# ScalarE's copy of a projection tile placed after a head's four exponentials

### Which function is being tuned?

```python
h = layernorm(x) * (1 + ca) + sa
q = apply_rope(h @ Wq.T); k = apply_rope(h @ Wk.T); v = h @ Wv.T
logits = where(causal, q @ k.T / sqrt(64), min)
attn = softmax(logits)
x = x + ga * ((attn @ v) @ Wo.T)
```

### What was edited?

Before, ScalarE did row tile 3, then the copy of the first projection tile that ends in the period, then row tiles 2, 0 and 1. Now it does the four row tiles one after another, and the copy after them. No instruction is added or taken away.

```diff
                 ended = [i for i in range(8, len(TILES)) if tile_period(i) == n]
                 if 0 <= n + 2 < HEADS:
-                    exps(n + 2, (3,))
+                    exps(n + 2, (3, 2, 0, 1))
                 for i in ended[:1]:
                     tile_out(i)
-                if 0 <= n + 2 < HEADS:
-                    exps(n + 2, (2, 0))
-                    exps(n + 2, (1,))
                 if n >= 1 and n % 2 == 1:
                     output_high(n // 2)
```

### Where does the old version spend its time?

The page is one execution under the profiler, slowest core; times in us unless marked ns, Lnnn a source line. Parts: engine busy times, 40 slices in busy tenths (PEclk is TensorE's granted clock), DMA queues, the critical chain, the costliest instruction groups (busy, mean ns, idle before and its releaser), DMA issues.

```text
span 501.5 us, 12249 instructions
## 1 busy us (share of the span) xinstructions
PE 448.0 (89%) x4504; PEld 315.2 (63%) x4504; DVE 365.1 (73%) x1020; ACT 350.7 (70%) x636; POOL 331.9 (66%) x256
## 2 busy tenths in 40 slices
PE   3776888999999999999998998998898897999985
PEld 3362566677777778776877776786764353564453
DVE  3587776888787878877887988898755749623645
ACT  3424889988888888888987979989625555623431
POOL 4125779996759976669999786744316456483573
PEclk9986999999999999999999999999999998999999
DMA  8146141666324457424346323381110000000001
GB/s 300 56 131 212 45 134 51 169 151 187 108 47 124 107 142 153 144 50 110 100 129 169 108 64 86 106 182 32 34 33 0 2 0 0 2 1 0 22 22 44
DMA packets 57277, 44.60 MB, mean 89 GB/s; under 512 B 36609, under 2 KB 48897, under 8 KB 57217
## 3 DMA queue, kind: packets, MB, share of 16 engines
q1 hardware_dynamic: 55728, 41.70, 31.2%
q10 hardware_dynamic: 1488, 2.10, 1.2%
HBM read 23.87 MB, written 11.53 MB: 71 GB/s over the span
## 4 chain that ended last, share of the span: by engine, by line
PE 41%; POOL 19%; issue 16%; ACT 13%; DVE 9%; DMA 2%; SPq 0%; POOLq 0%; ACTq 0%; DVEq 0%
PE ps L480 9%; PE ps L406 6%; PE ps L408 5%; PE ps L407 5%; POOL av_l L1475 5%; ACT prob L834 4%; PE ps L462 4%; PE ps L464 4%; POOL gsum L1536 3%; PE ps L500 2%; PE ps L504 2%; PE ps L502 2%; ACT ph L841 2%; POOL rot L1435 2%; POOL raw L1416 1%
## 5 line engine op out<-in xcount | busy, mean ns | idle before, releaser
L1158 DVE SCALAR_TENSOR_TENSOR pl<-ps,ph 128x512 f16<-128x512 f32 (+1 forms) x128 | 105.1, 821 | 42.7 <-ACT ph L841 40.0
L834 ACT ACTIVATE prob<-prob,least 128x512 f32<-128x512 f32 (+3 forms) x256 | 126.4, 555 | 0.0
L1150 DVE CUSTOM_DVE_ANT_0 prob<-ps,causal 128x512 f32<-128x512 f32 (+3 forms) x256 | 117.7, 484 | 8.5 <-PE ps L464 6.7
L841 ACT ACTIVATE ph<-ps 128x512 f16<-128x512 f32 (+1 forms) x128 | 85.5, 697 | 15.5 <-PE ps L480 13.9
L480 PE MATMUL ps<-ident,prob 128*128 128x128 f32 x640 | 87.3, 276 | 7.1 <-ACT prob L834 6.4
L462 PE MATMUL ps<-kT_h,qT 128*128 128x512 f16 (+3 forms) x256 | 76.7, 302 | 7.1 <-DMA qT<-spill 3.9
L480 PEld LDWEIGHTS ps<-ident,prob 128*128 128x128 f32 x640 | 68.1, 141 | 14.8 <-issue 8.0
L464 PE MATMUL ps<-kT_l,qT 128*128 128x512 f16 (+3 forms) x256 | 70.4, 302 | 0.0
L1440 POOL TENSOR_TENSOR on_l<-on,on_h 128x512 f16<-128x512 f32 x32 | 37.2, 1162 | 44.3 <-ACT on_h L848 44.3
L500 PE MATMUL ps<-vh,ph 128*128 128x65 f16 x640 | 64.9, 194 | 0.5 <-DVE pl L1158 0.4
L502 PE MATMUL ps<-vl,ph 128*128 128x64 f16 x640 | 65.0, 193 | 0.0
(11 more groups left out here) (180 smaller groups left out, 1021.3 us busy)
## 6 DMA issues: line engine op xcount, KB each, us to landing
spill<-rot SPq DMA_DIRECT2D x20, 512.0 KB, 3.5
qT<-spill SPq DMA_DIRECT2D x16, 512.0 KB, 3.6
wst<-chunks SPq DMA_DIRECT2D x30, 256.0 KB, 4.0
kT_h<-spill SPq DMA_DIRECT2D x8, 256.0 KB, 4.0
oT<-wmod ACTq DMA_DIRECT2D x3, 512.0 KB, 11.5
kT_l<-spill SPq DMA_DIRECT2D x4, 256.0 KB, 4.6
raw<-chunks SPq DMA_DIRECT2D x4, 256.0 KB, 4.6
out<-xs SPq DMA_DIRECT2D x4, 256.0 KB, 2.2
```

What stands on the lines that cost most here:

```text
L834: act.activation(prob[:, m % 2, c], prob[:, m % 2, c], ACT.Exp, bias=least[:, m % 2, qt:qt + 1], scale=-1.0).then_inc(exp_done, 1)
L841: act.activation(ph[:, m % 2, c], ps[:, PT_BANK:PT_BANK + 3, :].rearrange("p a b -> p (a b)")[:, c], ACT.Copy, scale=PROB_SCALE).then_inc( ...
L1150: ins = dve.tensor_tensor_reduce(prob[:, m % 2, at:at + w], ps[:, bank, off:off + w], causal[:, S - w:S], -1.0 / HD ** 0.5, 3.0e38, ALU.ad ...
L1158: dve.scalar_tensor_tensor(out=pl[:, m % 2, c], in0=ps[:, PT_BANK:PT_BANK + 3, :].rearrange("p a b -> p (a b)")[:, c], scalar=PROB_SCALE, ...
```

### What were the times without the change?

| | |
|---|---|
| time, median of 3 | 503.62 us (503.26 to 504.42) |
| profiled execution: time, span | 503.32 us, 501.5 us |
| TensorE busy | 448.0 us, 89% |
| VectorE, ScalarE, GpSimd busy | 365.1, 350.7, 331.9 us |
| ScalarE's exponentials, L834 | x256, 126.4 us, idle before 0.0 |
| ScalarE's copies of query and key tiles, L828 | x34, 20.3 us, idle before 22.6 us |
| ScalarE's copies of value tiles, L823 | x8, 4.7 us, idle before 4.3 us |
| granted TensorE clock, mean | 0.983 |

### What was predicted before the run?

The prediction took TensorE to set the attention's pace, waiting every few heads for ScalarE. Gains of 4 and 2.5 us, less 2 us for GpSimd, led to 499.2 us, between 496.3 and 502.2 us.

### What happened to the run time?

Run time went down by 2.4%.

| | before | after |
|---|---|---|
| time, median of 4 each, same chip | 503.50 us (503.26 to 504.42) | 491.73 us (490.69 to 492.21) |
| ratio to before, 95% interval | | 0.9761 (0.9745 to 0.9776) |
| span of the profiled execution | 501.5 us | 490.2 us |

What follows compares the result with a forecast made beforehand.

Steps and rivals of the forecast that it cites:

- Some ten heads, at about 0.4 us: 4 us.: TensorE's transposes in heads with projections: some ten of 14 waits for exponentials go, at about 0.4 us, 4 us to win.
- 6.5 us at most: Upper limit of the gain: 4 us from the transposes' waits together with 2.5 us where ScalarE is the chain.
- 7 times 0.35, or 2.5 us: Heads where ScalarE is the chain to the output projection: the copy's 0.35 us idle time goes, seven times, 2.5 us.
- GpSimd gets no faster; I take off 2 us.: GpSimd, busy 29.40 of 30 us from 240 to 270 us: heads that come earlier wait for it, 2 us off the gain.
- The copy comes later, but TensorE shouldn't feel that.: Short-wait heads: copies come up to 1 us later, but their bank is written again only two tiles later; no TensorE wait.
- The way to a slower kernel: Later copy delays the rotation on saturated GpSimd: three items, 1 us each, nothing else won, 506 us; slower had chance 0.06.

### Why was the prediction right in kind and wrong in size?

**The main cause.** ScalarE works through its program in order, and a tile's copy there waited for a projection that TensorE ends late in its period, while the exponentials behind the copy had their input (in all twelve heads looked at, 0.8 to 1.5 us before the first of them started). With the copy behind them they run in that idle time, and TensorE's transposes of the next period no longer stall. The measure here is the interval from a head's first transpose on TensorE to the next head's; there are 63 of them, and the change took 10.4 us off their sum. With only the 15 copies of late tiles moved, the 14 intervals that they reach took 68.57 us in place of 80.39, 11.8 us less and the same as with the whole change (68.61). With the copy left between the exponentials but made of a tile that was already finished, the kernel took 493.15 us against 503.9 for the kernel before in the same session: it was the wait that cost, not the 0.5 us of the copy. This mechanism is the one that was forecast. The page "PSUM — Partial Sum Buffer" of the Trainium skill, section "Engine vs sequencer instructions", says that the queues of ScalarE, VectorE and GpSimd are strictly first in, first out; this trace agrees, with 1.45 us of idle time at 192.25 us ahead of exponentials that ran at once in the run where that wait was gone.

**"Some ten heads, at about 0.4 us: 4 us."** This is the step that failed: the term for the transposes' stalls behind late tiles was sized at 4 us, and it measured 9.65 us in twelve intervals, 0.80 each. The "6.5 us at most" that was built on it was no ceiling. The 0.4 us came from the row of the transposes' waits (5.7 us in 14 places, twelve of them at these heads), and that row understates a stall. At the head looked at, the row has 0.40 us, but the ten transposes took 1.88 us from their start to the next instruction's, and 1.09 us undisturbed, so 0.79 us was lost. The whole of it stood on the weight-load rows of the same instructions (0.61 us "issue" and 0.21 us for the exponentials), which the prediction didn't read. Ten undisturbed transposes are drawn 1.26 us long and hold the engine for 1.09 us: a drawn end lies some 0.17 us late, and the idle time drawn behind it is too short by as much; the second piece of the stall isn't drawn as idle time at all. The page "Perfetto Trace Analysis" of the Trainium skill, section "Tensor Engine Instruction (MATMUL, LD_WEIGHTS)", says that a matmul's end in a profile is computed from the instruction's size and a delay of the SBUF, and not observed; these rows agree.

**What the prediction left out.** It counted from 60 us on. Before that the first two intervals, where late tiles end as well (copies that waited 2.32 and 1.43 us before the change), gave 2.13 us.

**"7 times 0.35, or 2.5 us" where ScalarE itself is the chain.** Seven intervals gave 2.37 us, four of them 0.46 to 0.47 each, and with the copies of late tiles alone moved all seven together stay at 36.30 us (36.35 before, 33.98 with the whole change). So the cause held, but that the sum came out is in part luck. The seven waits of the output projection that were counted and the seven intervals that gave are not the same: only three are in both (the waits at 147.98, 227.60 and 308.42 us). Of the other four waits one stands in a head with no copy and stayed at 0.28 us, one lies behind a late tile and is counted there, and two are in intervals that GpSimd then held back.

**"GpSimd gets no faster; I take off 2 us."** Right in kind, and 3.79 us in size. TensorE's waits in the four intervals concerned grew by 2.1 us, about what was forecast; the other 1.7 us go along with a lower granted clock behind the longest wait (last section), which the prediction had put at nothing. The chain that ended last, before (start, us, what), in a stretch where GpSimd is the chain:

```profile
224.32 0.53 ACT on_h L848
...
224.92 0.93 POOL on_l L1440
...
261.77 1.13 POOL on_l L1440
...
264.29 4.08 DMA oT<-on_l
268.36 0.24 issue
268.61 0.27 PE ps L406
```

The same stretch of the chain, after:

```profile
213.81 0.53 ACT on_h L848
...
214.41 0.93 POOL on_l L1437
...
251.25 1.13 POOL on_l L1437
...
253.77 3.31 DMA oT<-on_l
257.07 0.24 issue
257.32 0.27 PE ps L406
```

From its first to its last step in the stretch GpSimd takes 36.85 us before (224.92 to 261.77) and 36.84 us after (214.41 to 251.25). TensorE's heads in it became shorter, so TensorE now arrives earlier and waits 2.26 us for the outputs, against 1.49. With the rotation's sine product cut from 512 to 32 columns on GpSimd, the four intervals in which the output projection waited for GpSimd dropped from 26.48 to 20.07 us, and the kernel took 486.44 us.

**"The copy comes later, but TensorE shouldn't feel that."** Held: no wait of TensorE for a projection's copy shows in the profile after, and the 38 intervals that none of the effects above touches took 169.93 us against 169.96.

**The sum.** Forecast: 4 + 2.5 won, 2 given back, 4.5 us net. Measured in the intervals: 9.65 + 2.13 + 2.37 won, 3.79 given back, 10.4 us net. The forecast of 499.2 us, between 496.3 and 502.2, met 491.73 us. The way to a slower kernel, 506 us, was that the later copy delays the rotation on GpSimd where that is full. No such delay shows: GpSimd's full stretch took 36.84 us against 36.85. GpSimd gave back a quarter of what was won all the same, because TensorE came earlier.

### What carries over to other kernels?

Where an engine runs its program in order, put the instruction whose input comes last behind those whose input is there, even if its own result is wanted: look for idle time ahead of one instruction with ready work behind it. To size such a stall on TensorE, take the time from the start of the stalled group to the start of what follows it, and subtract the same in an undisturbed head; the wait rows of the matmuls showed half of it. Then ask which engine is already full over several heads: here GpSimd took 36.8 us for its stretch either way, and 3.8 us of the gain were lost there, 1.7 of them with the clock.

### What did the runs show of the hardware?

Behind the longer wait for GpSimd more was lost than its own length. The busy time by short stretches, after (length, busy of each engine, then granted TensorE clock, DMA share, GB/s):

```profile
254.00:256.00 2.00, 1.06 (x8) 0.51 (x6) 1.97 (x7) 2.00 (x6) 2.00 (x2) 1.00 0.65 111
256.00:258.00 2.00, 0.68 (x7) 0.64 (x8) 0.62 (x3) 1.03 (x3) 2.00 (x2) 1.00 0.24 41
258.00:259.00 1.00, 1.00 (x9) 0.78 (x7) 0.00 (x0) 0.00 (x0) 1.00 (x2) 0.66 1.07 315
259.00:260.00 1.00, 1.00 (x7) 0.66 (x6) 0.42 (x1) 0.00 (x0) 1.00 (x1) 0.50 1.10 234
260.00:261.00 1.00, 1.00 (x6) 1.00 (x5) 0.78 (x4) 0.16 (x1) 1.00 (x2) 0.50 0.95 209
261.00:262.00 1.00, 1.00 (x13) 0.99 (x11) 0.53 (x1) 0.44 (x1) 1.00 (x1) 0.63 1.02 250
```

TensorE idled 2.26 us and went on at 257.32; from 258 to 259 us the granted clock was 0.66 in the mean, then 0.50, which is 1.2 of 2.4 GHz, and from 262 us on 1.00 again. The ten transposes at 259.74 took 2.24 us in the record, against 1.26. In the kernel before, the 1.49 us of idle time at the same place was followed by no fall (granted clock 1.00 from 268 to 274 us), and in the run with less work on GpSimd, without the wait, it stayed at 1.00. In the two other runs whose wait at this place was as long (2.33 us with only the copies of late tiles moved, 2.26 us with the copy of a finished tile in the old place), the granted clock fell to 0.50 in the same way, within 1.1 us of TensorE's going on. So of the 2.44 us that the two intervals around this place (42 and 43) lost, the longer wait is 2.26 - 1.49 = 0.8 us, and the other 1.7 us go along with the lower clock. The size fits: from 258 to 262 us TensorE is busy throughout, and the granted clock falls short of 1.00 by 0.34 + 0.50 + 0.50 + 0.37 = 1.71 us in all, which is an estimate of the time lost by it. No run changed the clock alone.
